# Embedding weights loaded in eight pieces, attention weights prepared behind the first image, and a threshold search with one operand in PSUM

**Trace summary.** The page is one execution under the profiler, slowest core; times in us unless marked ns, Lnnn a source line. Parts: engine busy times, 40 slices in busy tenths (PEclk is TensorE's granted clock), DMA queues, the critical chain, the costliest instruction groups (busy, mean ns, idle before and its releaser), DMA issues. The chain is left out here.

```text
span 1957.5 us, 64821 instructions
## 1 busy us (share of the span) xinstructions
PE 1651.1 (84%) x19502; PEld 1277.4 (65%) x19503; DVE 1490.8 (76%) x4064; ACT 1274.8 (65%) x2404; POOL 1369.7 (70%) x2435
## 2 busy tenths in 40 slices
PE   3469999999999999999999999997311499999998
PEld 3346767676767676766676666665211398999997
DVE  4568888888888888888888888887259666666664
ACT  0137777777777777777777777775223377777775
POOL 4246777778777878777777777773467377777775
PEclk9679999999999999999999999998555699999999
DMA  6022232323232222222222222210134111111110
GB/s 144 19 46 62 53 75 52 72 52 72 55 69 56 68 57 67 57 67 58 66 59 65 60 64 61 63 47 14 56 100 143 34 59 55 55 54 50 54 55 22
DMA packets 129935, 119.33 MB, mean 61 GB/s; under 512 B 11311, under 2 KB 123734, under 8 KB 129754
## 3 DMA queue, kind: packets, MB, share of 16 engines
q1 hardware_dynamic: 117490, 97.36, 21.2%
q0 software_dynamic: 12384, 21.21, 3.0%
HBM read 87.40 MB, written 35.59 MB: 63 GB/s over the span
## 5 line engine op out<-in xcount | busy, mean ns | idle before, releaser
L970 DVE TENSOR_REDUCE mx<-ps 128x4 f32<-128x788 f32 x384 | 374.5, 975 | 32.6 <-PE ps L755 19.2
L499 ACT ACTIVATE pt<-ps 128x788 f32<-128x788 f32 x384 | 318.2, 829 | 86.8 <-PE ps L675 86.6
L647 PE MATMUL ps<-wfs,xs 121*128 121x193 f16 x3072 | 308.5, 251 | 9.9 <-DVE xs L926 7.9
L647 PEld LDWEIGHTS ps<-wfs,xs 121*128 121x128 f16 x3072 | 254.3, 99 | 41.8 <-issue 40.7
L1513 DVE TENSOR_TENSOR hl<-hf,hh 128x512 f16<-128x512 f32 x171 | 119.2, 697 | 147.0 <-ACT hh L1310 146.2
L1388 PE MATMUL ps<-xt,w1s 128*128 128x256 f16 x1710 | 197.4, 274 | 2.3 <-issue 2.1
L623 PE MATMUL ps<-wst,t 128*128 128x384 f16 (+1 forms) x1280 | 193.8, 290 | 3.4 <-DVE rb L977 3.4
L1281 POOL DMA_INDIRECT out_dram<-orow,xr x114 | 150.0, 1316 | 64.9 <-issue 51.6
L690 PE MATMUL ps<-pt,va 128*32 128x197 f32 (+1 forms) x3072 | 170.2, 339 | 19.5 <-ACT pt L499 19.4
L675 PE MATMUL ps<-q2t,kms 64*128 64x197 f16 x1536 | 133.4, 250 | 56.4 <-ACT pt L499 54.0
L1404 PE MATMUL ps<-w2s,hh 128*128 x1368 | 180.4, 246 | 0.0
(11 more groups left out here) (247 smaller groups left out, 4156.4 us busy)
## 6 DMA issues: line engine op xcount, KB each, us to landing
xb<-in_xt_dram SPq DMA_DIRECT2D x64, 741.1 KB
xr<-records SPq DMA_DIRECT2D x57, 196.0 KB, 2.5
hp<-hx SPq DMA_DIRECT2D x64, 96.0 KB
hr<-hp SPq DMA_DIRECT2D x64, 96.0 KB
f<-in_L_ffn_w_dram SPq DMA_DIRECT2D x8, 576.0 KB
wr<-in_wr_dram SPq DMA_DIRECT2D x1, 3630.0 KB
hp<-hx SPq DMA_DIRECT2D x64, 51.0 KB
hr<-hp SPq DMA_DIRECT2D x64, 51.0 KB
```

Of the source, the lines that this page charges most:

```text
L499: act.activation(pt[:, :, 2 * u:2 * u + 2, :].rearrange("p k c n -> p c k n"), ps[:, 2:4, 0:2 * TOK].rearrange("p c (k n) -> p c k n", k=2 ...
L647: last = pe.matmul(ps[:, 6, t * 256:t * 256 + D + 1], xs[:, a, k, t * P:(t + 1) * P], wfs[:, w, k, :], start=(k == 0 and j == 0), stop=(k ...
L970: dve.tensor_reduce(mx[:, :, 2 * u:2 * u + 2].rearrange("p q i -> p i q"), ps[:, 0:2, 0:2 * TOK].rearrange("p i (q n) -> p i q n", q=2), A ...
```

**Starting point.**

| what | us |
|---|---|
| time, median of three runs (lowest to highest) | 1959.42 (1957.08 to 1959.76) |
| the profiled execution, time and span | 1959.41, 1957.5 |
| embedding weights: VectorE's first and last product or sum starts | 29.52, 50.96 |
| attention weights: their first sum on TensorE, their last float16 part on VectorE starts | 58.17, 71.24 |
| first image's embedding on TensorE, next image's | 76.10, 93.47 |
| last scatter of a record issued | 1403.88 |
| search: first count, the next two, the count after the last step | 1436.33, 1438.61, 1440.88, 1529.23 |
| first expert tile: first read of its records issued, first VectorE operation | 1539.05, 1541.62 |
| TensorE, VectorE, ScalarE, GpSimd busy, share of the span | 84%, 76%, 65%, 70% |

**Task.**

```python
t = patches(concat([x] + four_shifts_by_one_pixel))       # 64 x 196 x 3840
tn = (t - mean) * rsqrt(var + 1e-5) * ln_gamma + ln_beta
h = concat([cls_tok, tn @ W + b])                         # 64 x 197 x 192
h = h + attention(layernorm(h), W_qkv, b_qkv, W_out, b_out)   # 12 heads, rotary
# switch layer on layernorm(h): 12608 tokens, 8 experts, capacity 1970
probs = softmax(xf @ switch_w + switch_b); prob_max = max(probs); routes = argmax(probs)
rank = position of the token among those of its expert, by falling prob_max
y = where(rank < capacity, gelu(xf @ w1[e] + b1[e]) @ w2[e] + b2[e], xf)
return h + y * prob_max
```

**Change tried.** The embedding weights are brought as eight DMAs of 96 rows, one for each tile, with the rest of the rows apart ahead of them. ScalarE makes the first product of each tile's fold, and VectorE adds the other four with one operation each. The first image is loaded between the fourth and the fifth piece, and the attention weights are prepared between the first image's embedding and the second's, with ScalarE making the high parts.

In the plan, TensorE turns the probabilities and SyncE writes them out before the engines meet at the end of the image loop, and they are read back ahead of the experts' weights. Half of the tile tables is made ahead of the search. The padding behind each expert's records goes out as plain DMAs of SyncE, ahead of the weights of expert 2, in place of indirect DMAs of GpSimd. The search has 29 steps, unrolled, holds `took` in PSUM, and takes `stepc` as a scalar operand. SyncE reads records as soon as the cut's count is known.

The diff, cut to its core:

```diff
             for s in range(-1, 7):
                 step(s, s % 2, s // 2)
+                if s < 0 and prepare is not None:
+                    prepare()
...
-            sp.dma_start(wr[:, :, :, :], wraw).then_inc(S["w_in"], 16)
             sp.dma_start(gb[:, 0, :, :], graw).then_inc(S["g_in"], 16)
-            sp.dma_start(gb[:, 1, :, :], braw).then_inc(S["b_in"], 16)
-            sp.dma_start(cst[:, :], consts).then_inc(S["c_in"], 16)
+            sp.dma_start(gb[:, 1, :, :], braw).then_inc(S["g_in"], 16)
+            sp.dma_start(cst[:, C_MULT:N_CONST], consts[:, C_MULT:N_CONST]).then_inc(S["c_in"], 16)
+            sp.dma_start(cst[:, 0:C_COS], consts[:, 0:C_COS]).then_inc(S["c_in"], 16)
...
+            sp.dma_start(wr[EVEN:KP, :, 0, :], wraw[EVEN:KP, :, 0, :]).then_inc(S["w_rest"], 16)
+            sp.dma_start(wr[EVEN:FULL, :, 1:SHIFTS, :], wraw[EVEN:FULL, :, 1:SHIFTS, :]).then_inc(S["w_rest"], 16)
...
+            def embedding(k):
+                sp.dma_start(wr[0:EVEN, k, :, :], wraw[0:EVEN, k, :, :]).then_inc(S[f"w_in{k}"], 16)
+            for k in range(KT // 2):
+                embedding(k)
+            sp.dma_start(xb[:, 0, :, 0:PATCHES], xt[0:1, :, :, :].rearrange("g p k t -> (g p) k t")).then_inc(S["x_in0"], 16)
+            for k in range(KT // 2, KT):
+                embedding(k)
             sp.dma_start(brow0[:, :], tokb.partition_broadcast(P)).then_inc(S["tb_in"], 16)
...
+            sp.dma_start(cst[:, C_COS:C_MULT], consts[:, C_COS:C_MULT]).then_inc(S["cs_in"], 16)
...
+            def first_shift(k):
+                act.wait_ge(S[f"w_in{k}"], 16)
+                act.activation(wf[:, k, 0:D], wr[:, k, 0, :], ACT.Copy, scale=gb[:, 0, k, 0:1]).then_inc(S["first"], 1)
...
+                for k in range(2):
+                    at = slice(KT // 2 * k, KT // 2 * (k + 1))
+                    act.wait_ge(S["prep"], PREP[f"centre{k}"])
+                    act.activation(wfs[:, 0, at, :], wf[:, at, :], ACT.Copy, scale=SCALE).then_inc(S["wfs_hi"], 1)
...
+            def weights_high():
...
+                act.activation(wst[:, 0, :], wstage[:, 0, :], ACT.Copy).then_inc(S["wst_hi"], 1)
+                act.activation(wst[:, 2, :], wstage[:, 1, :], ACT.Copy).then_inc(S["wst_hi"], 1)
+                act.activation(wst[64:P, 3, :], wstage[64:P, 2, :], ACT.Copy).then_inc(S["wst_hi"], 1)
...
+                if starts(s):
+                    for k in range(KT // 2):
+                        first_shift(k)
+                    act.wait_ge(S["zero"], 3)
+                    act.wait_ge(S["x_in0"], 16)
+                    act.activation(xs[:, 0, :, 0:PATCHES], xb[:, 0, :, 0:PATCHES], ACT.Copy).then_inc(S["xs_hi"], 1)
+                    for k in range(KT // 2, KT):
+                        first_shift(k)
+                    act.activation(xsq[:, :, 0:PATCHES], xb[:, 0, :, 0:PATCHES], ACT.Square).then_inc(S["sq"], 1)
+                    act.wait_ge(S["mem"], 1)
+                    embedding_high()
+                    return
...
-            run_images(act, step)
+            run_images(act, step, weights_high)
...
+            def bias(k):
+                pe.wait_ge(S[f"w_in{k}"], 16)
+                for n in range(SHIFTS):
+                    rows = KP if n == 0 else FULL
+                    last = pe.matmul(ps[:, 4, 0:D], gb[0:rows, 1, k, n:n + 1].broadcast_to([rows, P]), wr[0:rows, k, n, :],
+                                     start=(k == 0 and n == 0), stop=(k == KT - 1 and n == SHIFTS - 1))
+                return last
...
+            def folded(k):
+                pe.wait_ge(S["prep"], PREP[f"fold{k}"])
+                return pe.matmul(ps[:, 7, 0:D], ones[0:KP, :], wf[:, k, 0:D], start=(k == 0), stop=(k == KT - 1))
+            for k in range(KT - 1):
+                bias(k)
+                if k > 0:
+                    folded(k - 1)
+            folded(KT - 2)
+            folded(KT - 1).then_inc(S["prep_ps"], 1)
+            bias(KT - 1).then_inc(S["prep_ps"], 1)
...
+            def weights():
...
             for k in range(KT):
-                wait(dve, S["wf"], k - 1)
-                dve.tensor_tensor(wg[:, k % 2, :, :], wr[:, k, :, :], gb[:, 0, k, :].unsqueeze(2).broadcast_to([KP, SHIFTS, D]),
-                                  ALU.mult).then_inc(S["wg"], 1)
-                dve.wait_ge(S["wg"], k + 1)
-                dve.tensor_reduce(wf[:, k, 0:D], wg[:, k % 2, :, :].rearrange("p s d -> p d s"), AX.X, ALU.add).then_inc(S["wf"], 1)
...
-            dve.scalar_tensor_tensor(out=wf[:, :, 0:D], in0=ps[0:KP, 7, 0:D].unsqueeze(1).broadcast_to([KP, KT, D]), scalar=cst[0:KP, C_CENTRE:C_CENTRE + 1],
-                                     in1=wf[:, :, 0:D], op0=ALU.mult, op1=ALU.add).then_inc(S["centred"], 1)
-            dve.wait_ge(S["ones"], 2)
-            dve.wait_ge(S["centred"], 1)
-            dve.tensor_scalar(wfs[:, 0, :, :], wf[:, :, :], SCALE, None, ALU.mult).then_inc(S["ones"], 1)
...
+                dve.wait_ge(S[f"w_in{k}"], 16)
+                dve.wait_ge(S["first"], k + 1)
+                for n in range(1, SHIFTS):
+                    if n > 1:
+                        dve.wait_ge(S["prep"], PREP[f"fold{k}"] - SHIFTS + n)
+                    dve.scalar_tensor_tensor(out=wf[0:FULL, k, 0:D], in0=wr[0:FULL, k, n, :], scalar=gb[0:FULL, 0, k, n:n + 1], in1=wf[0:FULL, k, 0:D],
+                                             op0=ALU.mult, op1=ALU.add).then_inc(S["prep"], 1)
...
+            dve.wait_ge(S["prep_ps"], PREP_PS["gs"])
+            dve.wait_ge(S["prep"], PREP[f"fold{KT - 1}"])
+            for k in range(2):
+                at = slice(KT // 2 * k, KT // 2 * (k + 1))
+                dve.scalar_tensor_tensor(out=wf[:, at, 0:D], in0=ps[0:KP, 7, 0:D].unsqueeze(1).broadcast_to([KP, KT // 2, D]),
+                                         scalar=cst[0:KP, C_CENTRE:C_CENTRE + 1], in1=wf[:, at, 0:D], op0=ALU.mult, op1=ALU.add).then_inc(S["prep"], 1)
+            for k in range(2):
+                at = slice(KT // 2 * k, KT // 2 * (k + 1))
+                dve.wait_ge(S["wfs_hi"], k + 1)
+                dve.wait_ge(S["prep"], PREP[f"centre{k}"])
+                dve.scalar_tensor_tensor(out=wfs[:, 1, at, :], in0=wf[:, at, :], scalar=SCALE, in1=wfs[:, 0, at, :],
+                                         op0=ALU.mult, op1=ALU.subtract).then_inc(S["prep"], 1)
+            dve.wait_ge(S["prep_ps"], PREP_PS["bw"])
...
+            def weights():
...
+                dve.tensor_tensor(wst[:, 1, :], wstage[:, 0, :], wst[:, 0, :], ALU.subtract).then_inc(S["prep"], 1)
+                dve.tensor_tensor(wst[0:64, 3, :], wstage[0:64, 1, :], wst[0:64, 2, :], ALU.subtract).then_inc(S["prep"], 1)
+                dve.tensor_tensor(wst[96:P, 3, :], wstage[96:P, 2, :], wst[96:P, 3, :], ALU.subtract).then_inc(S["prep"], 1)
...
+                dve.wait_ge(S["cs_in"], 16)
+                dve.wait_ge(S["prep"], PREP["wfold"])
...
+            sp.wait_ge(S["prow"], 6)
+            sp.dma_start(pflat.rearrange("a i n -> i a n"), prow[:, :, :]).then_inc(S["pf_out"], 16)
             early_done(sp)
             sp.dma_start(c3[:, :], consts3).then_inc(S["c3_in"], 16)
+            sp.wait_ge(S["pf_out"], 16)
+            for e in range(EXPERTS):
+                sp.dma_start(eb[16 * e:16 * e + 16, :, :], pflat.rearrange("a i n -> a (i n)").rearrange("a (c n) -> c a n", c=16)).then_inc(S["eb_in"], 16)
...
             weights(0)
             weights(1)
...
-            sp.wait_ge(S["plan"], PLAN["prow"])
-            sp.dma_start(pflat.rearrange("a i n -> i a n"), prow[:, :, :]).then_inc(S["pf_out"], 16)
...
-            for e in range(2, EXPERTS):
-                weights(e)
             sp.wait_ge(S["padrec"], 1)
...
                 sp.wait_ge(S[f"sc_done{q}"], 16 * IMAGES)
+            sp.wait_ge(S["plan"], PLAN["tails"])
+            for e in range(EXPERTS):
+                end = sp.value_load(tails[0:1, e:e + 1], min_val=0, max_val=DUMMY - PT)
+                for t in range(2):
+                    sp.dma_start(records[bass.ds(end + t * P, P), :], padrec[:, :]).then_inc(S["tail_out"], 16)
+            for e in range(2, EXPERTS):
+                weights(e)
             sp.wait_ge(S["tail_out"], 32 * EXPERTS)
...
-            sp.wait_ge(S["plan"], PLAN["tables"])
+            sp.wait_ge(S["plan"], PLAN["cut_cnt"])
...
             lows(0)
...
-            for e in range(EXPERTS):
-                for t in range(2):
-                    pool.indirect_dma_start(records, bass.IndirectOffsetOnAxis(ap=tails[:, t, e:e + 1], axis=0), padrec[:, :],
-                                            None, bounds_check=DUMMY - 1, oob_is_err=False).then_inc(S["tail_out"], 16)
-            pool.wait_ge(S["tail_out"], 32 * EXPERTS)
             for e in range(1, EXPERTS):
                 lows(e)
             pool.wait_ge(S["plan"], PLAN["tables"])
...
-            pe.drain().then_inc(S["early"], 1)
-            early_done(pe)
             pe.wait_ge(S["pall"], 2 * IMAGES)
```

(92 more changed lines are left out.)

140 lines of the change are left out of this document (66 added, 74 removed).

**Effect.** New time over old: 0.963, so faster.

The kernel takes 1886.63 us after the change (1884.83 to 1887.79) against 1959.37 before: a ratio of 0.963, with a 95% interval of 0.9614 to 0.9647. The profiled execution took 1885.9 us, its span is 1884.1 (before: 1957.5). The sum of the prediction, 1885, is 0.1% off.

The account below looks back on a forecast made before the run. The prediction took TensorE's waits in the head and the plan to bound the kernel where the change acts, with image loop and expert tiles keeping their work: 1959.4 - 32 - 42 = 1885 us, range 1866 to 1908.

Parts of the forecast that it names:

- Head: Stretch before the first embedding at 76.10 us: folding in pieces and moving the attention weights start the second image some 32 us earlier.
- headline one: Head: the fold in pieces keeps pace with the DMA; sums end near 30, first embedding starts near 34 to 36 us.
- The attention weights: Head: about 15 us of preparation moves between first and second image, only a little shorter; gain 32 us, not 42.
- Plan: Last images to first expert tile at 1543.75 us: about 43 us gained, taken as 42; tiles start near 1500.
- the arrival of the probabilities: Plan: sent before the engines meet and read back ahead of the weights, they reach VectorE about 16 us earlier, near 1415.
- Search: Plan: with one operand in PSUM or as a scalar, 29 steps take 67 to 70 us, not 93; gain some 24.
- Early tables and earlier reads: Plan: tables made early and records read earlier give 3 to 4 us.
- the rival limit: Plan: GpSimd's last split, begun at 1519.94 before, should end at 1495 to 1503; the gain is taken as 42, not 43.
- The slower side: Padding's stores hold splits beyond 1522, small operations on PSUM gain nothing, pieces load no faster: about 1965 us, chance 0.02.

**Why the prediction was right.**

**The main cause.** The change takes 72.7 us from the kernel because TensorE waits less in two stretches: 34.2 us less in the head, up to the first image's normalization (84.61 to 50.46), and 39.9 less in the plan, from the loop's last scatter to the first expert product (144.8 to 104.9). The loop and the expert tiles keep their time to within 1 us. The prediction put 32 and 42 on these two and 1885 on the whole; 1886.63 was measured. That the sum is off by only 0.1% is partly luck: the predicted gain was 2 us too small in the head, 6 too small in the search and some 9 too large around the search, and these errors cancel.

**Head: the right size, and mostly from another term than the headline one.** The prediction said that a fold in pieces keeps pace with the DMA, that the column sums end near 30 and the first embedding starts at 34 to 36. The sums ended at 33.2, the first embedding started at 36.28. The last piece was taken up at 25.5 and VectorE's fold ended at 32.2, so the fold followed the DMA 7 us behind: VectorE set the end. Some 4 of these 7 us are four of its operations that ran beside GpSimd's preparation of the first image (the longest 2.04 us, an undisturbed one 0.42); no run moved that preparation away. With the fold made to wait for all eight pieces, the first normalization came at 61.83: overlapping the load is worth 11.4 of the 34.2 us there, 13.4 of the kernel's time. The other 22.8 us come, in that run, from a fold that starts 2.1 us earlier and takes 17.4 instead of 23.2 us, column sums beside it and not behind it (5.0 us), and a shorter way from the centring to the first normalization (16.2 us for 26.1).

**The attention weights: moved, as said, but not "only a little shorter".** The prediction expected them to shift between the first image and the second and to keep nearly all of their 15 us. From the first sum to the end of the last float16 part they took 15.2 us before and 8.2 after the change (41.77 to 49.99): VectorE takes up the first sum 2.3 us behind its start for 6.2, since the centring is no longer in front of it, and ScalarE makes the high parts. With TensorE and VectorE preparing them first again, the first normalization came 5.0 us later and the kernel took 1891.28 us, so the new place is worth some 5 us, part of it TensorE's clock (the weights' first sums ran at a granted 0.50 there, at 1.00 after the change). The first embedding came 39.8 us earlier (76.10 to 36.28) and the second 34.1 (93.47 to 59.40): 5.7 us were given back behind the first image, where the prediction allowed some 10. This is the term by which its 32 fell short.

**Plan: the arrival of the probabilities, as said.** They were to come 16 us earlier and came 15.4 earlier, counted from the last scatter (27.8 to 12.4). With the store and the reads put back behind the engines' meeting and the weights of two experts they came 15.2 us later and the kernel took 1902.96 us.

**Search: the mechanism right, the size too small.** The prediction read the stretched steps as operations with two SBUF operands beside GpSimd's splits, and gave 29 steps 67 to 70 us, a gain of some 24. They took 63.1, a gain of 29.8. Put back into SBUF alone, the same 29 unrolled steps took 89.6 us and the kernel 1905.57; put into PSUM alone in the kernel before, its 30 looped steps took 69.4 us instead of 92.9 and the kernel 1941.78. So the operands alone are worth 23.5 us in the kernel before and 26.5 in the one after. The predicted 24 had to hold the step left out (2.2 us) as well. The mis-sized terms are two: the unrolling, which the prediction gave nothing and which leaves a step of 2.18 us where the loop's took 2.31 on average (some 4 us in 29 steps; no run changed it alone), and a rest of stretching in the 67 to 70 us, above 29 quiet steps of 2.27 (65.8), which didn't come.

**Behind the search: the limit seen and priced too low.** Early tables and earlier reads were to give 3 to 4 us, and GpSimd's last splits, named as the rival limit, took only 1 us off the predicted gain (43 to 42). The splits cost more. From the search's last count to the first expert product it takes 22.6 us after the change, 19.5 before; in the run with the search's value back in SBUF, where the splits are over by then, 15.8. So without the splits the tables and reads give 3.6 us, as predicted, and the splits beside them cost 6.7. The last split ended at 1467.6, inside the predicted 1495 to 1503 once the head's gain is taken off (1461 to 1469 by 34), and 5 us behind the tables. While the splits run, the tie's comparison takes 1.95 us for 0.63, the scan 3.12 for 1.80, the first tile's two `xn` together 1.99 for 0.67, its `st` 2.09 for 0.56, and `base` then waits 2.2 us for GpSimd's small operations, which stand behind the last split. Another 2.1 us go by between the arrival of the probabilities and the search: 1.2 of them a product over 128x8 that takes 1.44 us for 0.23 and ends with an operation of GpSimd on the experts' biases (1386.5), the rest the early tables. By marks the plan's terms are -15.4 (arrival) + 2.1 (up to the search) - 29.8 (search) + 2.3 (up to the tables) - 3.2 (up to the first tile's `xn`) + 4.0 (up to the product) = -40, near 42 because the 6 us that the search gave beyond its estimate nearly cover the 9 by which the rest missed.

**What holds the splits.** Sixteen stores of padding take SyncE from 1388.95 to 1401.5, and the weights of expert 2 go out behind them. But these weights also wait for the buffer of expert 0, which GpSimd has split at 1398.6, so the stores hold them for under 3 us. With the stores moved behind all weights the last split ended 2.6 us earlier and the kernel took 1884.35 us; the times of the two kernels overlap, and the trace shows 2.7 us less from the arrival of the probabilities to the first product. In that place the stores held the reads of records, which started at 1463.39 instead of 1460.81 and took back some 1 us. How far the splits could be pushed with both out of the way, or with a third buffer, wasn't tried.

**The slower side.** The case in which padding on SyncE holds the splits beyond 1522 had the right mechanism, at a fraction of its price: the splits bind by a few us, and the stores hold them by under 4. Its other two parts, a search that gains nothing from PSUM and pieces that load no faster, did not come about.

**What to carry to other kernels.**

When several engines wait in a stage, price each wait by what would end last once it is gone: here GpSimd's splits, which had ended 15 us ahead of the tables, ended 5 us behind them and took back 6.7 us. A tiny operation inside a serial loop is worth a look at where its operands lie: one value of 128 numbers held in PSUM and one taken as a scalar operand took 23.5 us from a search that had GpSimd at work beside it. And a transfer that everything downstream hangs on goes out as early as its data allow: put behind the engines' meeting and the loads of two experts' weights, a store and eight reads cost 16 us.

**What the runs showed of the hardware.**

The small operations did not run slower beside GpSimd, they waited: with the search's value put back into SBUF, `cand`, with two tensors in SBUF, started 0.2 us into a split of 2.36 us and ended with it, 2.21 us later; with one operand in PSUM it took 0.22 us in all 29 steps, beside splits or not. The Trainium skill (SBUF — State Buffer, section "Who interferes with whom") says that a VectorE instruction with two SBUF inputs contends with a GpSimd instruction that reads SBUF, and not with one that only writes it. Both halves agree with the traces here. In the head, the first 16 operations of the fold, which have two inputs in SBUF, run largely beside GpSimd's memsets and take 0.43 us each (6.86 / 16); of the last 16, those beside GpSimd's operations that read take up to 2.04.

It was not expected that operations with a single tensor in SBUF wait as well: `tie` (128x788, from one tensor and a scalar) took 1.95 us beside the splits and 0.63 without them, two `xn` (128x192) 1.99 and 0.67. The count over the same 128x788, which also adds up its result, took 1.02 to 1.03 us in every step, splits or not, and `below`, one tensor of 128x1 and a scalar, 0.21 in all 29. The same section says that `copy`, `cast` and `tensor_scalar` can enter a two-port mode that takes the shared ports, when their operands meet its conditions, and that the form of `tensor_scalar` that also writes out its accumulator doesn't. The waits of `tie` and `xn` and the steady count agree, though no run here switched the mode alone.

The wait goes both ways: beside the scan, GpSimd's split of 128x1152 took 3.73 us instead of 2.37, so what VectorE does behind the search also delays the engine that by then sets the end.
